# Delta-rule block of a MetaFormer kernel: fewer, wider transfers of the inverse, and the next unit's first keys turned ahead of the last back product

### What does this kernel compute?

```python
def step(S, inp):                      # one chunk of 16 tokens, per head of 16 channels
    qi, ki, vi, bi = inp
    kk = jnp.einsum('bhid,bhjd->bhij', ki, ki)
    T = eye + jnp.where(strict, bi[..., :, None] * kk, 0.0)
    rhs = bi[..., None] * (vi - jnp.einsum('bhcd,bhde->bhce', ki, S))
    U = jax.scipy.linalg.solve_triangular(T, rhs, lower=True)
    qk = jnp.einsum('bhid,bhjd->bhij', qi, ki)
    O = jnp.einsum('bhcd,bhde->bhce', qi, S) + jnp.einsum('bhij,bhje->bhie', jnp.where(incl, qk, 0.0), U)
    S_new = S + jnp.einsum('bhcd,bhce->bhde', ki, U)
    return (S_new, O)
...
q = l2norm(heads(jax.nn.silu(t @ Wq)))     # k, v and beta likewise, 12 heads
o = delta_rule_chunked(q, k, v, beta)
out = t + o @ Wo
```

### Which lines change?

The scratch tensors in DRAM get rows for whole tiles: kk_rows [2, UT, 256, C] (two buffers by turns) and x_rows [UT, 256, C] (one for all units). In them the chunk b of a strip stands at row 128 b + p for kk_rows, so that two DMAs of 112 partitions take x_T out in place of eight of 16. For the way back two DMAs of 128 partitions read x_rows at an offset of 0 or 112 rows; the rows between the systems, which four DMAs from the tile zeros fill once at the start (x_zeros), bring the zeros of the other chunk with them. The four DMAs on each side that use the layout by systems stay. SyncE also waits for x_zeros, and for x_in of the unit before ahead of writing x_rows.

On PE, `turn_keys` of the first two tiles waits for o_copied_d (outputs copied) in place of y_copied; the wait on y_copied moves to `grams`. For units from 2 on, the keys of tile 0 are turned within `out_of(h)`, between the back products of tiles 2 and 3, and ScalarE copies them ahead of the last copy_y. `apply_inverse` starts with one more keep_warm, 512 wide (bank 3), ahead of its wait for x_in. On VectorE `finish` comes behind all four mask_grams.

```diff
--- before.py
+++ after.py
@@ -837,13 +837,15 @@
             y_sb = sb("y_sb", [P, UT, C], ctx=ctx)
             bank = ps("bank", [P, 8, 512], ctx=ctx)
             got = sb("d_got", [P, 2, UT, 2, C], ctx=ctx)
-            kk_rows = dram("kk_rows", [UNITS, SYS, K, C])
-            x_rows = dram("x_rows", [UNITS, SYS, K, C])
+            ROWS = 2 * P
+            HALF_AT = P - K
+            kk_rows = dram("kk_rows", [2, UT, ROWS, C])
+            x_rows = dram("x_rows", [UT, ROWS, C])
 
             names = ("d_weights", "d_const", "d_pads", "d_pool", "d_dve", "t_ready", "t_turned", "t_copied", "qk_psum", "v_psum", "qk_act", "v_act",
                      "squares", "gates", "roots", "scaled", "k_subs", "kq_turned", "kq_copied", "gram", "kk_done", "mt_done",
                      "kk_out", "kk_in", "x_done", "x_out", "x_in", "c_psum", "parted", "w_copied", "u_psum", "u_ready", "s_psum", "s_ready",
-                     "q_psum", "q_copied", "o_psum", "o_copied_d", "y_psum_d", "y_copied", "y_added", "squared", "summed", "combined", "fetched0", "fetched1")
+                     "q_psum", "q_copied", "o_psum", "o_copied_d", "y_psum_d", "y_copied", "y_added", "squared", "summed", "combined", "fetched0", "fetched1", "x_zeros")
             S = {s: sem("d_" + s) for s in names}
 
             halves_of = lambda ap: ap.rearrange("p (b t) -> p b t", t=K)[:, 0:4:3, :]
@@ -900,27 +902,33 @@
                         sp.dma_start(w_all[:, :, n * C:n * C + w.shape[1]], w.rearrange("(k c) o -> c k o", k=2)).then_inc(S["d_weights"], 16)
                     sp.dma_start(w_o[:], wo.rearrange("(k c) o -> c k o", k=2)).then_inc(S["d_weights"], 16)
                     fetch_pairs(1)
+                    for n in range(UT):
+                        sp.dma_start(x_rows[n].rearrange("(g s) c -> g s c", s=STRIP)[:, K:STRIP, :], zeros[:]).then_inc(S["x_zeros"], 16)
                     for h in range(UNITS):
                         if h + 2 < UNITS:
                             fetch_pairs(h + 2)
-                        tokens = lambda rows: rows[h].rearrange("(n g b) s c -> g b s n c", g=NS, b=2)
-                        places = [(g, b, STRIP * g + K * b) for g in range(NS) for b in range(2)]
+                        by_system = lambda rows, f: rows.rearrange("n (g s) c -> (n g) s c", s=STRIP)[:, 0:K, f * HS * K:(f + 1) * HS * K]
                         at = slice(slot(h, 0), slot(h, 0) + UT)
                         sp.wait_ge(S["kk_done"], 2 * UT * (h + 1))
-                        for g, b, p0 in places:
-                            sp.dma_start(tokens(kk_rows)[g, b], x_T[p0:p0 + K, at, b, :]).then_inc(S["kk_out"], 16)
-                        sp.wait_ge(S["kk_out"], 128 * (h + 1))
+                        for b in range(2):
+                            p0 = K * b
+                            sp.dma_start(kk_rows[h % 2, :, P * b:P * b + HALF_AT, :].rearrange("n p c -> p n c"),
+                                         x_T[p0:p0 + HALF_AT, at, b, :]).then_inc(S["kk_out"], 16)
+                        sp.wait_ge(S["kk_out"], 32 * (h + 1))
                         for f in range(HG):
                             sp.dma_start(kk[SYS * f:SYS * (f + 1), :, :, :].rearrange("p s h t -> p s (h t)"),
-                                         kk_rows[h, :, :, f * HS * K:(f + 1) * HS * K]).then_inc(S["kk_in"], 16)
+                                         by_system(kk_rows[h % 2], f)).then_inc(S["kk_in"], 16)
                         sp.wait_ge(S["x_done"], h + 1)
+                        sp.wait_ge(S["x_zeros"], 16 * UT)
+                        if h:
+                            sp.wait_ge(S["x_in"], 32 * h)
                         for f in range(HG):
-                            sp.dma_start(x_rows[h, :, :, f * HS * K:(f + 1) * HS * K],
+                            sp.dma_start(by_system(x_rows, f),
                                          inv[SYS * f:SYS * (f + 1), :, :, :].rearrange("p s h t -> p s (h t)")).then_inc(S["x_out"], 16)
                         sp.wait_ge(S["x_out"], 16 * HG * (h + 1))
-                        for g, b, p0 in places:
-                            sp.dma_start(x_T[p0:p0 + K, at, b, :], tokens(x_rows)[g, b]).then_inc(S["x_in"], 16)
-                    sp.wait_ge(S["x_in"], 128 * UNITS)
+                        for b in range(2):
+                            sp.dma_start(x_T[:, at, b, :], x_rows[:, HALF_AT * b:HALF_AT * b + P, :].rearrange("n p c -> p n c")).then_inc(S["x_in"], 16)
+                    sp.wait_ge(S["x_in"], 32 * UNITS)
 
                 @block.tensor
                 def _(pe):
@@ -971,7 +979,7 @@
                         if tile >= 2:
                             pe.wait_ge(S["kq_copied"], 4 * (tile - 1))
                         if h >= 2 and m < 2:
-                            pe.wait_ge(S["y_copied"], (h - 2) * UT + 3 + m)
+                            pe.wait_ge(S["o_copied_d"], (h - 2) * UT + 3 + m)
                         if h < 2 and m == 1:
                             pe.wait_ge(S["v_act"], 2 * UT * (h + 1))
                         for x, lo in enumerate((C, C + CK, 0, CK)):
@@ -981,6 +989,8 @@
                     def grams(h, m):
                         tile, u, b0 = h * UT + m, m % 2, 4 * (m % 2)
                         pe.wait_ge(S["kq_copied"], 4 * tile + 4)
+                        if h >= 2 and m < 2:
+                            pe.wait_ge(S["y_copied"], (h - 2) * UT + 3 + m)
                         if tile >= 2:
                             pe.wait_ge(S["mt_done"], tile - 1)
                         for f in range(2):
@@ -993,7 +1003,8 @@
                         last.then_inc(S["gram"], 1)
 
                     def both(h):
-                        turn_keys(h, 0)
+                        if h < 2:
+                            turn_keys(h, 0)
                         for m in range(UT):
                             if m + 1 < UT:
                                 turn_keys(h, m + 1)
@@ -1042,12 +1053,15 @@
                         for m in range(UT):
                             if m + 1 < UT:
                                 outputs(h, m + 1)
+                            elif h + 2 < UNITS:
+                                turn_keys(h + 2, 0)
                             back(h, m)
 
                     def apply_inverse(h, m):
                         tile, n, b0 = h * UT + m, slot(h, m), 4 * (m % 2)
                         if m == 0:
-                            pe.wait_ge(S["x_in"], 128 * (h + 1))
+                            keep_warm(pe, bank[:, 3, :], ones, 1, fresh=True)
+                            pe.wait_ge(S["x_in"], 32 * (h + 1))
                             pe.wait_ge(S["scaled"], 3 * h + 3)
                         if m < 2:
                             if h + 1 < UNITS:
@@ -1212,7 +1226,8 @@
                                        ACT.Copy, scale=-1.0).then_inc(S["kq_copied"], 1)
 
                     def both(h):
-                        copy_keys(h, 0)
+                        if h < 2:
+                            copy_keys(h, 0)
                         for m in range(UT):
                             if m + 1 < UT:
                                 copy_keys(h, m + 1)
@@ -1237,6 +1252,8 @@
                         for m in range(UT):
                             if m + 1 < UT:
                                 copy_outputs(h, m + 1)
+                            elif h + 2 < UNITS:
+                                copy_keys(h + 2, 0)
                             copy_y(h, m)
 
                     def split_keys(h, m):
@@ -1489,14 +1506,11 @@
                                 for m in range(UT):
                                     combine(h + 3, m)
                             add_outputs(h)
-                            for m in range(2):
-                                mask_grams(h + 2, m)
-                            finish(h)
-                            for m in range(2, UT):
+                            for m in range(UT):
                                 mask_grams(h + 2, m)
                         else:
                             add_outputs(h)
-                            finish(h)
+                        finish(h)
                         if h + 1 < UNITS:
                             for m in range(2):
                                 select(h + 1, m)
```

### What did one profiled run look like?

How to read it: one execution, slowest core, us unless ns; L and a number is a source line. 1 busy time by engine, 2 the same in 40 slices (tenths; PEclk the granted TensorE clock), 3 DMA queues, 4 the chain that set the end, 5 groups by cost and what they waited for, 6 DMA issues and landing times. The chain is left out here.

```text
span 1662.4 us, 47223 instructions
## 1 busy us (share of the span) xinstructions
PE 1321.0 (79%) x18098; PEld 1101.4 (66%) x18099; DVE 852.1 (51%) x2123; ACT 605.1 (36%) x1314; POOL 377.1 (23%) x369
## 2 busy tenths in 40 slices
PE   5696428999999955698898888888423999999984
PEld 2265318999999933465566665566312999999981
DVE  4435683333333346576686687552276333333335
ACT  2112563333333325443453454411246333333322
POOL 3200423444444430000000000000043344444430
PEclk9556658999999977699798799878655999999995
DMA  8711301111111121211202201210860111111117
GB/s 178 203 35 30 114 1 44 50 50 50 50 50 50 50 79 20 59 24 39 61 13 51 61 12 32 42 22 4 238 187 13 46 49 50 49 50 49 49 43 228
DMA packets 125894, 104.89 MB, mean 63 GB/s; under 512 B 56116, under 2 KB 113428, under 8 KB 125748
## 3 DMA queue, kind: packets, MB, share of 16 engines
q1 hardware_dynamic: 108208, 60.16, 14.2%
q0 software_dynamic: 13824, 33.11, 6.2%
q10 hardware_dynamic: 3720, 9.54, 2.0%
HBM read 70.98 MB, written 31.78 MB: 62 GB/s over the span
## 5 line engine op out<-in xcount | busy, mean ns | idle before, releaser
L625 PE MATMUL psY<-w,hT 128*128 x1704 | 300.6, 326 | 2.3 <-DVE hT L681 2.3
L625 PEld LDWEIGHTS psY<-w,hT 128*128 128x128 f32 x1704 | 283.1, 190 | 2.7 <-issue 2.7
L690 DVE TENSOR_TENSOR y<-psY,b 128x192 f32<-128x192 f32 x142 | 50.8, 358 | 372.1 <-PE psY L625 372.1
L715 POOL DMA_INDIRECT y_rows<-y,row x142 | 140.3, 988 | 341.4 <-DVE y L690 333.4
L448 POOL TENSOR_TENSOR w_tail<-w_tail,tail_hi 66x768 fp32r<-66x768 f32 x16 | 29.7, 1858 | 790.3 <-ACT tail_hi L417 790.3
L654 ACT ACTIVATE h<-psU 128x768 f32<-128x768 f32 x142 | 115.3, 812 | 151.5 <-PE psU L602 151.5
L648 ACT ACTIVATE xT_hi<-psX 128x256 fp32r<-128x256 f32 x144 | 55.4, 385 | 302.2 <-PE psX L583 302.2
L707 POOL DMA_INDIRECT xt<-xn_rows,token x146 | 141.8, 971 | 59.5 <-issue 42.0
L681 DVE COPY hT<-psH 128x768 f32<-128x768 f32 x142 | 135.9, 957 | 32.9 <-PE psH L615 26.4
L100 PE MATMUL bank<-ones 128*128 128x128 f32 (+2 forms) x238 | 95.7, 500 | 33.9 <-DMA w_o<-in_L_conv_Wo_dram 16.0
L615 PE MATMUL psH<-ident,h 128*128 128x128 f32 x852 | 118.7, 276 | 1.8 <-ACT h L654 1.8
(11 more groups left out here) (229 smaller groups left out, 2489.4 us busy)
## 6 DMA issues: line engine op xcount, KB each, us to landing
xn_rows<-moe_area SPq DMA_DIRECT2D x16, 384.0 KB, 5.7
d_got<-y_rows SPq DMA_DIRECT2D x32, 192.0 KB, 3.3
w<-y_rows SPq DMA_DIRECT2D x32, 192.0 KB, 5.0
w<-in_L_ffn_w_down_dram SPq DMA_DIRECT2D x6, 768.0 KB, 11.4
w<-in_L_ffn_W_dram SPq DMA_DIRECT2D x6, 768.0 KB, 9.6
xc<-in_x_dram SPq DMA_DIRECT2D x8, 384.0 KB, 7.6
w<-in_L_ffn_w_up_dram SPq DMA_DIRECT2D x8, 384.0 KB, 9.8
w<-in_L_ffn_w_up_dram SPq DMA_DIRECT2D x16, 192.0 KB, 10.5
```

Of the source, the lines that this page charges most:

```text
L625: last = pe.matmul(psY[:, 0:C], hT[:, u, k, :], w2[:, k, bass.ds(e, 1), :], start=k == 0, stop=k == FK - 1)
L715: pool.indirect_dma_start(y_rows, bass.IndirectOffsetOnAxis(row[:, tile:tile + 1], 0), y[:, tile % 2, :], None).then_inc(y_out[tile % 2], 16)
```

### How long did it take before?

| | |
|---|---|
| median of 3 runs | 1674.65 us (1673.63 to 1681.47) |
| profiled execution | 1664.11 us, of which the span is 1662.4 us |
| mean granted TensorE clock | 0.846 |
| PE busy | 1321.0 us (79%) |
| PE weight loads | 1101.4 us (66%) |
| VectorE busy | 852.1 us (51%) |
| ScalarE busy | 605.1 us (36%) |
| GpSimd busy | 377.1 us (23%) |

### What happened to the run time?

New time over old: 0.9948, so faster.

| | before | changed |
|---|---|---|
| median | 1672.22 us (22 runs) | 1665.7 us (22 runs) |
| ratio | | 0.9948, 95% interval 0.9927 to 0.997 |
| profiled execution's span | 1662.4 us | 1657.5 us |

The ratio and its interval go by the fast runs alone, those at most 1.5% above the fastest of their kernel; so it is not the quotient of the two medians, 0.9961.

A forecast was written before the change was run, and what follows sets the result against it. It took PE's idle time ahead of eight apply_inverse starts, six waiting last for x_T, as the bound. Direct gains 5.8 + clock 3.5 = 9.3 us, ratio 0.9944, median 1665.3 us; range 1656 to 1674.

The forecast's parts named there:

- The pair of transfers: Two DMAs for x_T in place of eight: 4.8 us from first issue to PE, the transfer coming 1.5 us sooner.
- S0: PE's start of apply_inverse ahead of the scan of unit 0, idle 5.11 us for x_T; forecast gain 1.50 us.
- S1 to S7: PE's seven later starts of apply_inverse; forecast gains in order 0.26, 1.09, 1.50, 0.26, 0.40, 1.15 and -0.40 us.
- Keys turned earlier: Tile 0's turn ahead of the last back product: ScalarE's second copies start 0.45 us sooner after units 0 to 5.
- VectorE's order: finish behind the masks costs nothing there and removes the mask's bound on two starts of apply_inverse.
- the 0.83 us: PE's idle time for VectorE's mask of a Gram tile, ahead of two of the eight starts of apply_inverse.
- The sum at the starts: Each start of apply_inverse gains the smaller of PE's and the transfer's gain; together 5.8 us.
- A start that moves by some time moves the scan and the end by the same.: From apply_inverse's start to the scan nothing else is late, so each start's gain passes in full to the end.
- rival (d): PE's instruction supply adds a full wait behind each start of apply_inverse: 9.4 us slower, 1684.1 us; chance 0.08.
- The clock: Two phases from start to scan keep the high clock through their four keep_warms: some 3.5 us gained.

The follow-up runs named there:

- the four comparisons: The changed kernel's instructions compared four times with the kernel before: 0.9948, 0.9992, 0.9966 and 0.9969; weighted together 0.9967.
- the kernel with the transfers only: The kernel before with all SyncE edits and PE's x_in counts, nothing else of the change: ratio 1.000 (0.9977 to 1.0023).
- the later start: The changed kernel with three more 512-wide keep_warms ahead of the wait for x_in at each start of apply_inverse: 0.9958 (0.9922 to 0.9995).
- the two kernels with fewer and more instructions: The changed kernel with half of apply_inverse's products left out, 0.9687 of before; with 36 small spread products added ahead of each tile, 1.0354 of before.

### Why was the prediction right, and where it was not?

The predicted time was met (1665.3 and 1665.7), by luck for a part: the four comparisons together put the effect at 5.5 us, 60% of the forecast, and the kernel before had a median of 1672.22 us now, where the forecast started from 1674.65.

**The pair of transfers.** Forecast 4.8 us from first issue to PE. Where the changed kernel still waits for it: 5.94 us at S0, 5.58, 4.70 and 5.16 at S1, S3 and S7, 5.3 in the mean. The eight transfers of before took 6.2 to 7.0 us, so the term was about 1.0 us at a start, not 1.5. The zeros and kk_rows cost nothing that shows.

**Keys turned earlier.** Right. (0.9 - 0.33 us is 0.57, where the prediction has 0.45; the slip is worth half a microsecond in the sum.) PE's idle time for ScalarE in the first parts fell from 13.9 to 10.4 us, and is still 14.8 in the kernel with the transfers only. The turn stands between the back products, the first Gram product at 800.21 has no idle time ahead of it (0.56 before), and copy_y follows the copies of the keys:

```profile
797.51 0.60 PE L986 MATMUL bank<-ident,raw 128*96 128x128 f32 x4
...
797.95 0.82 PE L1047 MATMUL bank<-w_o,o_T 96*128 96x192 f32 x4
...
798.15 0.38 ACT L1216 ACTIVATE k_T<-bank 96x256 f32<-96x256 f32 x1 [0.33 <-PE bank L986]
...
799.83 0.33 ACT L1248 ACTIVATE y_sb<-bank 128x192 f32<-128x192 f32 x1
```

**VectorE's order.** Right. `finish` begins at 807.40, behind the last masks (806.28), and the 0.83 us are gone. Without the new order they decide at four starts of the kernel with the transfers only (S2, S4, S5, S6).

**The sum at the starts.** Undersized. The prediction had 4.3 us for S1 to S7; the first parts of the turnarounds are 10.1 us shorter on the mean of four traces. By the table of parts PE's idle time there fell by 9.5 us for x_T, 3.5 for ScalarE and 1.7 for VectorE. Its busy time rose by only 3.3, where seven new keep_warms are 7.1 us of work at the high clock: the granted clock over the stage is higher too (0.90 to 0.93 for 0.88 and 0.89), and this difference of 3.8 is the greater part of the 5.8 that the prediction missed.

**"A start that moves by some time moves the scan and the end by the same."** This is the step that failed. Of the 10.1 us, 8.0 came back between start and scan. The stops at the ends of the pieces, the later start and the two kernels with fewer and more instructions say why: the idle time for x_T had been time in which instructions came in. Without it the waits for them grew by 10.2 us, while the higher clock took 3.8 off the products. The prediction had this as rival (d), with a chance of 0.08, a price of 1.9 us at each start and 0.73 us as the point from which it decides. Its mechanism was there, at 8.0 / 7 = 1.1 us a start; it made no loss only because the starts had moved by more than forecast. The evidence that I held against it (S3's phase of 11.7 us beside S5's 11.8) was two rows of one trace.

**The clock.** Forecast 3.5 us, through the four keep_warms ahead of the scan at S2 or S6. The granted clock there is 0.79 (806 to 822) and 0.68 (1054 to 1070), for 0.50 and 0.64 before, yet the phases there last 15.4 and 16.2 us for 15.0 and 13.3, 1.0 of it the new keep_warm. Their waits for instructions have grown to 3.8 and 3.6 us, from 1.8 (0.38 at the products, 1.43 at a keep_warm) and 1.4. Over the seven second parts PE's busy time for the same products fell by 3.8 us, near the 3.5 that was forecast for all. How much of the 5.5 us is clock and how much is direct, no run here separates, since work that gets shorter there can turn into waits for instructions.

The Trainium skill, page "Runtime: NRT & Kernel Launch", section "Instruction fetch mechanics", says that instructions come in blocks of 16 KiB, 256 instructions, and that crossing a boundary is "mostly hidden". The size agrees with the pages of the profiles (112 packets, 1.84 MB) and with the stops every 128 products of two instructions. The second does not hold in this stretch: PE stops at the boundaries for up to 3.5 us, and a block costs 3.6 to 3.9 us, PE's own time for its instructions among them.

### What carries over to other kernels?

When an idle time goes, look at what else went on in it: here it was PE's own supply of instructions, which no semaphore shows. Count the instructions between two waits that nothing explains: if it is 256 again and again, it is the supply. In unrolled code with many small instructions 256 take at least 3.3 us to come in here, so small tiled products at some 6 ns an instruction (192 in 1.17 us) run well ahead of the supply; of the ways tried here only fewer instructions shortened the stretch by much. What is given back can also go through the clock, as in the kernel with the transfers only: compare PE's busy time beside the waits. An effect of 0.3% needs more than one comparison and more than one trace of each kernel.

### What did the runs show of the hardware?

PE's stops without a releaser stand where a piece of 16 KB ends, 128 products (256 instructions) apart in 130 of 138 counts in 14 traces. No two pieces start less than 3.28 us apart. Where PE's instructions are dense, a piece costs 3.6 us (18 added) to 3.9 us (12 left out), 14 to 15 ns an instruction, PE's own time included. In the scan of unit 2, with 25 us for its eight steps and four pieces, no issue wait shows. PE takes instructions in while it is busy with long ones: after 3.9 us of 512-wide keep_warms it went over the end of a piece without a stop. Small products on one place of the array and of PSUM take 35 ns each (60 in 2.08 us), spread over twelve places 11 ns (70 in 0.79 us).
